# Probabilities of query blocks 4 and 5 turned by VectorE instead of TensorE, and TensorE's own turned blocks grouped by two slots

## What was changed

The four units of blocks 5 and 4 (u = 12 to 15) are "far" as well, in all pairs but the last. VectorE turns them in squares. The squares of two blocks and two heads now go in one DMA: 12 DMAs for blocks 7 and 6, 12 for blocks 5 and 4, where there were 12 for block 7 and 12 for block 6. The diagonal squares of blocks 7 and 6 are copied by ScalarE in four copies (eight before), those of blocks 5 and 4 by GpSimd in four copies. What TensorE still turns stands, in an even slot, behind the filler and, in the next odd slot, ahead of the scores, so that the two lie together; ScalarE and VectorE follow the same order. Some fillers move by a slot, two blocks of scores are laid out differently in PSUM, and the bias is loaded later, into a tile that is free by then.

```diff
-def far(u):
-    return block_of(u) >= 6
+def far(pair, u):
+    return u >= T and (pair < PAIRS - 1 or block_of(u) >= 6)
@@ slot_jobs: order of the ring's jobs @@
-        names += {6: ["o_0"], 7: ["o_1"], 11: ["o_2"], 14: ["o_3", "o_4"], 15: ["o_5", "o_6", "o_7"]}.get(u, [])
-    return names
+        names += {6: ["o_0"], 7: ["o_1"], 8: ["o_2"], 14: ["o_3"], 15: ["o_4", "o_5", "o_6", "o_7"]}.get(u, [])
+    return turned + names if u % 2 else names + turned
@@ squares and their places @@
-            return far_sb[32 * a:32 * a + 32, 2 * batch:2 * batch + 2, b, 0:32 * (8 - batch)]
+            return far_sb[batch][32 * a:32 * a + 32, :, b, :]
-            return turned1[32 * b:32 * b + 32, :, 3 - batch, a, 0:32 * (8 - batch)]
+            return turned1[32 * b:32 * b + 32, 4 - 4 * batch:8 - 4 * batch, a, 0:32 * (8 - 2 * batch)]
@@ sync @@
                 if g >= 1:
-                    move_far(g - 1, 1)
+                    move_far(g - 1, 1, 0, 8)
+                    if g + 1 < PAIRS:
+                        turn_query(g + 1, 0, 0)
+                        turn_query(g + 1, 0, 1)
+                    move_far(g - 1, 1, 8, 12)
...
                 if g + 1 < PAIRS:
-                    move_far(g, 0, 0, 8)
                     turn_query(g + 1, 1, 0)
-                    move_far(g, 0, 8, 12)
                     turn_query(g + 1, 1, 1)
-                else:
-                    move_far(g, 0)
-            move_far(PAIRS - 1, 1)
+                move_far(g, 0)
@@ tensor: fillers @@
-                if u == 8 and old:
+                if u == 8 and old:
+                    output(g - 1, 2, g)
+                if u == 9 and old:
                     start_attend1(g - 1, g)
                     attend(g - 1, 1, 0, 2)
-                if u == 9 and old:
+                if u == 10 and old:
                     attend(g - 1, 1, 2, 4)
-                if u == 10 and old:
+                if u == 11 and old:
                     attend(g - 1, 1, 4, 8)
-                if u == 11 and old:
-                    output(g - 1, 2, g)
...
@@ tensor: main loop (scalar and vector likewise) @@
-                    score(g, u)
-                    turn(g, u)
-                    filler(g, u)
+                    if u % 2 == 0:
+                        score(g, u)
+                        filler(g, u)
+                        turn(g, u)
+                    else:
+                        turn(g, u)
+                        score(g, u)
+                        filler(g, u)
@@ scalar @@
-                if u in (14, 15):
-                    keep_far(g, 0, (0, 1) if u == 14 else (2, 3))
-                if old and u in (0, 5, 6, 7):
-                    keep_far(g - 1, 1, (max(u - 4, 0),))
+                if u == 14:
+                    keep_far(g, (0,))
+                if u == 15:
+                    keep_far(g, (1, 2))
+                if u == 0 and old:
+                    keep_far(g - 1, (3,))
@@ gpsimd @@
+            def keep_near(n):
+                pool.wait_ge(att_lo_set, 2 * n + 1)
+                pool.wait_ge(far_turned, 8 * n + 8)
+                if n >= 1:
+                    pool.wait_ge(att_done, 2 * n)
+                for a in range(4):
+                    pool.tensor_copy(far_home(1, a, a), far_group(1, a, a)).then_inc(near_kept, 1)
...
                 if old:
                     rest_of_attended(g - 1, 0)
+                    keep_near(g - 1)
@@ vector @@
+                if u == 0 and old:
+                    turn_far(g - 1, 13)
                 if u == 1 and old:
-                    invert(g - 1, 1)
+                    turn_far(g - 1, 14)
+                    turn_far(g - 1, 15)
+                if u == 5 and old:
+                    invert(g - 1, 1)
-                if u == 8:
-                    invert(g, 0)
                 if u in (9, 10):
                     turn_far(g, u - 1)
-                if u == 11 and old:
+                if u == 11:
+                    invert(g, 0)
+                    turn_far(g, 10)
+                if u == 12 and old:
                     scale_attended(g - 1, 1)
-                    add_output(2, g)
-                if u in (12, 13):
-                    turn_far(g, u - 2)
+                if u == 13:
+                    turn_far(g, 11)
+                if u == 14 and nxt:
+                    turn_far(g, 12)
...
```

More of the change, by code:

```diff
@@ L79, in slot_jobs @@
     pair, unit = turned_in(g, u)
-    names = [f"t{unit}_{c}" for c in range(pieces(unit))] if pair >= 0 and not far(unit) else []
+    turned = [f"t{unit}_{c}" for c in range(pieces(unit))] if pair >= 0 and not far(pair, unit) else []
+    names = []
     nxt, old = g + 1 < PAIRS, g >= 1
@@ L100, in evictor @@
         unit, c = (int(n) for n in name[1:].split("_"))
-        return "dve" if c == 1 or (pieces(unit) == 1 and unit % 2 == 1) else "act"
+        return "dve" if c == 1 or unit in (1, 3, 5) else "act"
     return {"a": "raw", "b": "raw", "k": "key", "v": "act"}.get(name[0].lower(), "dve")
@@ L167, in build @@
         q_lo = sb("q_lo", [P, 2, S], F32R)
-        probs_sb = sb("probs_sb", [P, 4, 6 * P])
-        far_sb = sb("far_sb", [P, 4, 4, 8 * 32])
+        probs_sb = sb("probs_sb", [P, 4, 4 * P])
+        far_sb = [sb("far_sb0", [P, 4, 4, 8 * 32]), sb("far_sb1", [P, 4, 4, 6 * 32])]
         turned0 = sb("turned0", [P, 2, 4, BANK])
-        turned1 = sb("turned1", [P, 2, 4, 4, 8 * 32])
+        turned1 = sb("turned1", [P, 8, 4, 8 * 32])
         raw = sb("raw", [P, 2, 2, BANK])
@@ L198, in build @@
         inv_row = sb("inv_row", [32, 2, P])
-        bias_sb = sb("bias_sb", [P, D])
         rank_sb = sb("rank_sb", [P, T, NE])
@@ L237, in build @@
         hr_w = qw_sb[:, D:D + KD * HW].rearrange("p (k n) -> p k n", k=KD)
+        bias_sb = swp[:, 0, :]
         base_hi = [c1_hi[:, :].rearrange("p (k n) -> p k n", k=2), c1_lo[:, :].rearrange("p (k n) -> p k n", k=2)]
@@ L267, in half, with score_ps @@
             return slice(c * BANK, (c + 1) * BANK)
+        def score_ps(u):
+            both = bank_ps[:, 2 * (u % 2):2 * (u % 2) + 2, :].rearrange("p c w -> p (c w)")
+            lo = BANK - width(u) // 2 if pieces(u) == 2 else 0
+            return both[:, lo:lo + width(u)]
         def score_pieces(u):
[L271 to L282, removed]
+            n, w = pieces(u), width(u)
+            return [(score_ps(u)[:, c * w // n:(c + 1) * w // n], slice(c * w // n, (c + 1) * w // n)) for c in range(n)]
         def far_probs(u):
-            return far_sb[:, u - T, :, 0:32 * (block_of(u) + 1)]
+            return far_sb[(u - T) // 4][:, 2 * (block_of(u) % 2) + u % 2, :, 0:32 * (block_of(u) + 1)]
         def far_group(batch, a, b):
-            return far_sb[32 * a:32 * a + 32, 2 * batch:2 * batch + 2, b, 0:32 * (8 - batch)]
+            return far_sb[batch][32 * a:32 * a + 32, :, b, :]
         def far_home(batch, a, b):
-            return turned1[32 * b:32 * b + 32, :, 3 - batch, a, 0:32 * (8 - batch)]
+            return turned1[32 * b:32 * b + 32, 4 - 4 * batch:8 - 4 * batch, a, 0:32 * (8 - 2 * batch)]
         def probs(u):
-            return probs_sb[:, u % 4, 0:width(u)]
+            if u < T:
+                return probs_sb[:, u % 4, 0:width(u)]
+            return far_sb[1][:, 2 * (block_of(u) % 2) + u % 2, :, :].rearrange("p b n -> p (b n)")[:, 0:width(u)]
         def turned(unit, c):
@@ L351, in build @@
         far_kept = sem("far_kept")
+        near_kept = sem("near_kept")
         inverted = sem("inverted")
@@ L422, in move_far @@
             def move_far(n, batch, lo=0, hi=12):
-                sp.wait_ge(far_turned, 4 * n + 2 * batch + 2)
+                sp.wait_ge(far_turned, 8 * n + 4 * batch + 4)
                 if n >= 1:
@@ L491, in _ @@
                     sp.dma_start(base_w, ffn_w[:, 0:KD * D].rearrange("p (k n) -> p k n", k=KD)).then_inc(ld_ffn, 16)
-                if g + 1 < PAIRS:
-                    turn_query(g + 1, 0, 0)
-                    turn_query(g + 1, 0, 1)
+                    sp.dma_start(bias_sb, bias.partition_broadcast(P).rearrange("p a s -> p (a s)")).then_inc(ld_ffn, 16)
+                if g == 0:
+                    turn_query(1, 0, 0)
+                    turn_query(1, 0, 1)
                 write_inverse(g, 0)
@@ L572, in turn @@
                 pair, unit = turned_in(g, u)
-                if pair < 0 or far(unit):
+                if pair < 0 or far(pair, unit):
                     return
@@ L586, in attend @@
                     for h in range(2):
-                        src = turned1[:, h, s // P:, :, 32 * j:32 * j + 32] if c else turned0[:, h, j, s:]
+                        src = turned1[:, 2 * (s // P) + h::2, :, 32 * j:32 * j + 32] if c else turned0[:, h, j, s:]
                         mm = pe.matmul(bank_ps[R * h:R * h + R, ATT_BANK, s:], values[:, j, :], src,
@@ L631, in start_attend1 @@
             def start_attend1(n, g):
[L633 to L637, removed]
+                pe.wait_ge(far_moved[0], 12 * UNF * (n + 1))
```

(102 more changed lines are left out.)

13 lines of the change are left out of this document (6 added, 7 removed).

## The program it belongs to

```python
c_q, c_kv = hidden @ w_q_down, hidden @ w_kv_down
q_nope, q_rope = split heads of c_q @ w_q_up_*          # rope applied to q_rope, k_rope
q_lat  = einsum('bhsd,hdr->bhsr', q_nope, wuk)
scores = (einsum('bhsr,btr->bhst', q_lat, c_kv)
          + einsum('bhsd,btd->bhst', q_rope, k_rope)) / sqrt(DN + DR)
probs  = softmax(where(causal, scores, min))
out    = (einsum('bhst,btr->bhsr', probs, c_kv) -> per-head w_uv) @ w_out
x = layernorm(x + out);  x = layernorm(x + ffn(x))
```

## Where the time went without the edit

| | before |
|---|---|
| time, median of 3 | 753.29 us (753.24 to 754.78) |
| profiled execution, its own time | 754.22 us |
| its span | 752.4 us |
| TensorE matmul busy | 712.3 us (95%) |
| VectorE busy | 511.2 us (68%) |
| ScalarE busy | 481.4 us (64%) |
| GpSimd busy | 396.2 us (53%) |
| DMA moved | 72.17 MB |
| chain that ended last | TensorE 74%, VectorE 10%, issue 6%, ScalarE 5%, DMA 2% |

### One profiled run, no edit

One profiled execution on the slowest core, in us unless ns is written; L12 is line 12 of the kernel. 1 busy time (PEld: TensorE's weight loads), 2 busy tenths in 40 slices (PEclk: granted clock), 3 DMA queues, 4 the chain that ended last, 5 costly groups with the idle time before them and its releaser, 6 DMA issues.

```text
span 752.4 us, 12104 instructions
## 1 busy us (share of the span) xinstructions
PE 712.3 (95%) x3769; PEld 507.5 (67%) x3769; DVE 511.2 (68%) x1201; ACT 481.4 (64%) x1068; POOL 396.2 (53%) x336
## 2 busy tenths in 40 slices
PE   7868899999999999999999999999999999998796
PEld 3546567676767777776767676767677777664675
DVE  1547467676767686767677676767686867778565
ACT  1355658576776767585858585767767675755434
POOL 1055647475656565556657474647465665503461
PEclk9898899999999999999999999999999999999999
DMA  8316523333342424242423233343424232521002
GB/s 303 90 37 198 134 73 82 106 89 111 76 123 67 119 68 133 56 133 56 114 78 86 94 89 106 88 112 72 128 65 120 70 98 57 169 76 45 1 1 112
DMA packets 53312, 72.17 MB, mean 96 GB/s; under 512 B 11008, under 2 KB 36480, under 8 KB 52992
## 3 DMA queue, kind: packets, MB, share of 16 engines
q1 hardware_dynamic: 53248, 71.39, 33.8%
HBM read 35.83 MB, written 2.23 MB: 51 GB/s over the span
## 4 chain that ended last, share of the span: by engine, by line
PE 74%; DVE 10%; issue 6%; ACT 5%; DMA 2%; SPq 1%; POOL 1%; ACTq 0%; DVEq 0%; POOLq 0%
PE bank_ps L588 17%; PE bank_ps L564 9%; PE bank_ps L579 8%; PE bank_ps L568 7%; PE bank_ps L566 7%; PE bank_ps L611 4%; PE bank_ps L613 3%; PE bank_ps L612 3%; DVE bank_ps L1145 2%; PE bank_ps L597 2%; DVE y L1192 2%; PE bank_ps L529 2%; ACT raw L829 2%; ACT probs_sb L878 1%; PE bank_ps L707 1%
## 5 line engine op out<-in xcount | busy, mean ns | idle before, releaser
L1145 DVE CUSTOM_DVE_ANT_0 bank_ps<-bank_ps,maskrow 128x128 f32<-128x128 f32 (+7 forms) x256 | 195.3, 763 | 165.0 <-PE bank_ps L568 163.6
L1028 POOL TENSOR_TENSOR swp<-swp,cos_sin 64x512 f32<-64x512 f32 x62 | 79.3, 1278 | 152.6 <-DMA swp<-raw 150.4
L878 ACT ACTIVATE probs_sb<-bank_ps,low_col 128x128 f32<-128x128 f32 (+2 forms) x192 | 122.1, 636 | 36.6 <-DVE low_col L1145 30.9
L878 ACT ACTIVATE far_sb<-bank_ps,low_col 128x1024 f32<-128x1024 f32 (+1 forms) x64 | 68.0, 1062 | 116.3 <-DVE low_col L1145 110.3
L588 PE MATMUL bank_ps<-turned,values 128*64 128x512 f32 (+3 forms) x768 | 141.1, 496 | 0.1
L564 PE MATMUL bank_ps<-key_hi,q_hi 128*128 128x512 f32 (+4 forms) x384 | 122.4, 373 | 13.0 <-DMA key_lo<-key_lo 7.7
L564 PEld LDWEIGHTS bank_ps<-key_hi,q_hi 128*128 128x128 f32 x384 | 68.8, 190 | 77.0 <-issue 49.7
L1039 POOL TENSOR_TENSOR q_lo<-raw,q_hi 128x512 fp32r<-128x512 f32 x62 | 78.9, 1283 | 68.6 <-ACT q_hi L834 67.1
L566 PE MATMUL bank_ps<-key_lo,q_hi 128*128 128x512 f32 (+4 forms) x384 | 112.0, 346 | 0.0
L568 PE MATMUL bank_ps<-key_hi,q_lo 128*128 128x512 f32 (+4 forms) x384 | 111.7, 345 | 0.0
L579 PE MATMUL bank_ps<-id,probs_sb 128*128 128x128 f32 x672 | 106.5, 275 | 1.2 <-ACT turned L860 0.9
(11 more groups left out here) (157 smaller groups left out, 1087.1 us busy)
## 6 DMA issues: line engine op xcount, KB each, us to landing
turned<-far_sb SPq DMA_DIRECT2D x192, 64.0 KB, 2.0
turned<-far_sb SPq DMA_DIRECT2D x192, 56.0 KB, 2.0
qw_sb<-in_qw SPq DMA_DIRECT2D x16, 576.0 KB, 4.8
ow_sb<-in_ow SPq DMA_DIRECT2D x16, 576.0 KB, 6.7
swp<-raw SPq DMA_DIRECT2D x128, 64.0 KB, 2.4
att<-inv_rows SPq DMA_DIRECT2D x64, 128.0 KB, 2.8
y<-in_x SPq DMA_DIRECT2D x1, 2048.0 KB, 10.5
out<-turned SPq DMA_DIRECT2D x8, 256.0 KB, 2.0
```

The lines of the kernel that those rows point to most:

```text
L878: act.activation(o, scores, ACT.Exp, scale=-1.0, bias=low_col[:, u:u + 1], accum_out=sum_col[:, u // 8, column(u):column(u) + 1]).then_inc ...
L1028: pool.tensor_tensor(swp[rows, c, :], swp[rows, c, :], cos_sin[rows, 1, cols], ALU.mult).then_inc(rope_set, 1)
L1145: dve.tensor_tensor_reduce(out=o, in0=o, in1=by_piece(maskrow[:, S - width(u):], u), scale=-SCALE, scalar=BIG, op0=ALU.add, op1=ALU.min, a ...
```

## Forecast, written ahead of the run

The prediction took TensorE to bound the main loop and summed 753.3 - 40 (transposes) - 6 (changeovers) + 4 (new waits from VectorE's queue) = 711 us, 8 in 10 between 702 and 726.

## On the chip

New time over old: 1.0329, so slower.

| | before | changed | ratio of the runs [95% interval] |
|---|---|---|---|
| time, median | 753.26 us (751.64 to 754.78, 4 runs) | 778.07 us (776.60 to 779.48, 4 runs) | 1.0329 [1.0299, 1.036] |

The account below looks back on a forecast made before the run.

Parts of the forecast that it names:

- saves four changeovers a pair: 6 us over 16 pairs: TensorE, units 0 to 7: turned blocks grouped over two slots save four changeovers of about 0.1 us a pair, 6 us.
- What leaves TensorE's queue should leave the time, as long as nobody else becomes late.: TensorE, blocks 5 and 4: transposes removed give 0.66 us a slot, 2.6 us a pair, 40 us over 15 pairs.
- They fit into the 8.01 us in which GpSimd waits; the rotary products then start about when they do now.: GpSimd, between attended rest and first rotary product: four 32x768 copies of 1.9 us, 7.7 us a pair, delay nothing.
- the forecast of the squares: Blocks 5 and 4 turned by VectorE instead of TensorE: 40 us gained, 4 us lost to new waits, without the grouping's 6.
- the forecast 2.64 less 0.27: Per pair: 2.64 us gained from transposes leaving TensorE, less 0.27 us for waits from VectorE's longer queue.
- VectorE: 0.98 and 0.85 us for the added transposes.: VectorE, four more square transposes a pair: about 0.98 us (768 columns) and 0.85 us (640), 3.7 us together.
- the 0.27 us a pair allowed for new waits: VectorE, slots 14 to 1: its longer queue brings some waits back, stated as 0.3 us a pair, 4 us in all.
- The strongest way to the other side: GpSimd copies take 3.5 us each, rotary products and query rounding come 6 us late a pair: about 760 us; slower 0.05.

## Looking back

### Why the prediction was wrong

The prediction said: TensorE bounds the loop; the transposes that leave its queue give 40 us, the grouping of the others 6 us by fewer changeovers, VectorE's longer queue takes 4 back; 711 us. Measured were 778.07 us against 753.26.

**The main cause: the grouping costs time instead of giving it.** The kernel with the squares and without the grouping takes 731.09 us, and the grouping put on top makes it 778.07, 47 us more. Put on the kernel before alone, it makes 783.91 us of 751.65. The failed step is the term "saves four changeovers a pair: 6 us over 16 pairs", which priced the new order by TensorE's changeovers (between transposes and other matmuls) alone and left out what the order does to the waits of slots 2 to 5. With the old order in these slots on all three engines, and the grouping kept in slots 6 to 9, the time is 731.36 us.

**How it costs.** TensorE's jobs take three PSUM banks in turn. Two of the fillers in slots 2 and 3 are m, the fused query weights of the next pair, and n, the fused output weights. The old order was turned block, m, turned block, n, so that n got the bank of a turned block. The new one is m, turned block, turned block, n, and n gets the bank of m. VectorE frees that only after the exponential of slot 2 and ScalarE's copies of the latent weights. TensorE waits about 2.15 us there in each pair, and in 12 of 13 pairs its granted clock falls with it from 1.00 to 0.50, mostly for about 3.4 us; the pair whose clock did not fall took 39.81 us, its neighbour 41.34. With the turned block of slot 2 alone put ahead of its filler the kernel takes 748.98 us and the clock stays up. That is 29 us of the 47. The rest are waits from the new order on ScalarE and VectorE in the same slots: with TensorE's order alone put back in slots 2 to 5 the time is 749.85 us, with that of all three engines 731.36. One edit of it was tried alone: VectorE's mask of slot 3 ahead of the latent weights and of the put down (the copy of a turned block out of its bank), beside the turned block put back in slot 2, gives 741.08 us. For the last 10 us no single edit was tried; of the traces, n still waits 1.1 us with the new order on ScalarE, where the put down of unit 0 comes behind the exponential, and 0.6 us with the old one. That the put down makes these 10 us is argued from the rows, not tried alone.

A sign that fits is named in the Trainium skill, "Perfetto Trace Analysis", section "Optimization Strategy": the same gap repeating on the engine that should be saturated can mean too little SBUF or PSUM for the next tile. The trace agrees: the gap stands in each pair at the same matmul. But the number of banks was the same before; the order of use had changed.

**"What leaves TensorE's queue should leave the time, as long as nobody else becomes late."** Right for the queue: from the first query matmul of slot 12 to the scores of slot 2 TensorE took 15.01 us before (312.14 to 327.15) and takes 12.27 us now (326.12 to 338.39), 2.74 us less where 2.6 were forecast. But the condition did not hold. The squares alone gave 20.6 us, not 40 - 4 = 36.

**"They fit into the 8.01 us in which GpSimd waits; the rotary products then start about when they do now."** The price was too high, 0.82 us a copy and not 1.9, and the copies delay nothing on the chain. What was overlooked is the other pair of rotary products, for the second query half. From ScalarE's copy in slot 12 to their end they took 11.5 us before and take 11.2 now; TensorE's slots in the same stretch became 2.7 us shorter. So ScalarE, which rounds their result in slots 0 and 1, waits 0.7 us a pair. With that rounding two slots later the kernel without grouping takes 723.32 us, 8 us less. The 7 us that are still missing to the forecast of the squares are not in the repeating part: in the traces, 13 pairs in the middle take 2.37 us each less than before, which is the forecast 2.64 less 0.27. Up to them only 1.2 us is gained instead of 4.7, and behind them 1.0 is lost. The prediction priced 15 equal pairs; why the first two and the end give less stays open.

**"VectorE: 0.98 and 0.85 us for the added transposes."** Measured 0.974 and 0.822 us. The sizes were right, and the 0.27 us a pair allowed for new waits is what the 13 pairs in the middle lose in the kernel of 723.32 us. That VectorE makes this loss was not tried.

**The strongest way to the other side** named a late query rounding by GpSimd copies of 3.5 us, about 760 us. The kernel did end on that side, but the copies took 0.82 us: a late rounding took part (without grouping, moving it gives 8 us), through the other pair of rotary products.

### What to carry to other kernels

An order of work is a term of its own, on every engine that it is written for. Before jobs are regrouped in a ring of n buffers, write down who holds the buffer that each job gets, n jobs back, and what that holder's release waits for; short jobs with early releases between long ones are there for a reason. When work leaves the bounding engine, look for chains through the other engines that were just hidden under it: the copy, DMA and rotary products here took 11.5 us before and 11.2 after, and 2.7 us less of cover made them end too late.

### What the runs showed of the hardware

A wait of 2.11 to 2.21 us on TensorE in each pair of some 41 us was enough to bring its granted clock from 1.00 to 0.50 in 12 of 13 pairs, the fall coming between 0.5 us before the end of the wait and 1.5 us behind it. Waits of 1.45 us (the rounding two slots later, 748.13 us) and of 1.07 us (the turned block of slot 2 ahead of its filler, 748.98 us) in the same place brought no fall. This made 0.7 us of wait worth some 2 us a pair. The Trainium skill, "TensorE: Matmul & The Clock Gate", section "HAM oscillation — how this bites in real kernels", tells of a loop whose recurring waits for DMA, about 3 to 5 us long, throttle TensorE again each time round. The trace agrees that a recurring wait does this, but here 2.2 us were enough, shorter than the page's waits.

GpSimd's copy of 32x768 took 823 ns, while its two-operand products of 64x512 took about 1.28 us: a column costs 1.07 ns in the copy and 2.5 ns in the product.
